# Made rows written over their rows, GpSimd's mask steps in quarters, scaling in halves, and new tables of turns

**Trace summary.** The page is one execution under the profiler, slowest core; times in us unless marked ns, Lnnn a source line. Parts: engine busy times, 40 slices in busy tenths (PEclk is TensorE's granted clock), DMA queues, the critical chain, the costliest instruction groups (busy, mean ns, idle before and its releaser), DMA issues. The chain is left out here.

```text
span 1253.0 us, 28475 instructions
## 1 busy us (share of the span) xinstructions
PE 1100.1 (88%) x10976; PEld 807.9 (64%) x10976; DVE 784.9 (63%) x2241; ACT 627.9 (50%) x1383; POOL 446.4 (36%) x849
## 2 busy tenths in 40 slices
...
GB/s 273 44 2 110 206 261 207 228 191 128 178 161 82 14 140 181 107 73 1 3 2 1 2 58 337 16 10 162 61 145 66 190 151 9 2 150 76 204 286 154
...
## 3 DMA queue, kind: packets, MB, share of 16 engines
...
## 5 line engine op out<-in xcount | busy, mean ns | idle before, releaser
L3174 POOL DMA_INDIRECT L3f_rows<-xn,slabG x64 | 63.1, 986 | 105.4 <-DVE slabG L3049 81.3
L1953 DVE TENSOR_REDUCE slabA<-bank 128x2 f32<-128x512 f32 x128 | 79.0, 682 | 9.2 <-PE bank L1824 9.0
L2587 DVE TENSOR_REDUCE slabB<-bank 128x1 f32<-128x512 f32 x128 | 78.5, 679 | 2.9 <-PE bank L2410 2.9
L3091 DVE TENSOR_TENSOR slabG<-bank,slabG 128x256 f32<-128x256 f32 x48 | 20.1, 420 | 89.3 <-ACT slabG L3152 89.3
L1050 ACT ACTIVATE slabA<-bank,slabA 128x128 f32<-128x128 f32 x184 | 52.6, 372 | 36.2 <-PE bank L943 36.2
L2438 PE MATMUL bank<-slabW,slabB 128*64 128x256 f32 x256 | 69.0, 392 | 0.0
L2022 ACT ACTIVATE slabE<-bank 128x512 f32<-128x512 f32 x112 | 58.6, 614 | 14.7 <-PE bank L1863 14.3
L943 PE MATMUL bank<-slabA 128*128 128x128 f32 x368 | 53.6, 292 | 12.5 <-DMA slabA<-e_w_dram 11.9
...
L1380 PE MATMUL bank<-slabC,slabB 128*128 128x128 f32 x448 | 58.9, 288 | 3.9 <-DVE slabE L1686 3.4
L1218 POOL DMA_INDIRECT L0f_rows<-xn,slabA x32 | 31.6, 989 | 80.0 <-DVE slabA L1195 65.0
L1380 PEld LDWEIGHTS bank<-slabC,slabB 128*128 128x128 f32 x448 | 56.4, 204 | 4.6 <-DVE slabE L1686 3.6
...
## 6 DMA issues: line engine op xcount, KB each, us to landing
...
```

The source lines that it names most:

```text
L1953: V.tensor_reduce(nmx[:, :, c, 32 * j + HD:32 * j + HD + 1], b.ap.rearrange("p (i s) -> p i s", i=2), AX.X, ALU.max, negate=True).then_inc ...
L2587: V.tensor_reduce(nmx[:, i, 64 * e + k:64 * e + k + 1], b.ap, AX.X, ALU.max, negate=True).then_inc(*dve.tell(*b.read))
L3174: G.indirect_dma_start(sent[u % 2][r], bass.IndirectOffsetOnAxis(ap=to[u % 2][:, k, 2 * t + r:2 * t + r + 1].bitcast(U32), axis=0), xn[:, ...
```

**Timings so far.**

- median of 3 runs: 1262.39 us (1260.57 to 1263.97)
- profiled execution: 1254.32 us, with a span of 1253.0 us
- PE busy: 1100.1 us, 88%
- DVE busy: 784.9 us, 63%
- ACT busy: 627.9 us, 50%
- POOL busy: 446.4 us, 36%
- first stage L0f: blocks from about 138 to 192 us and 220 to 286 us
- GpSimd's masks for L2x: 338.88 to 358.6 us

**Reference program.**

```python
# L0f: two experts of eight for each token
probs = softmax(x @ router_w.T + router_b)
topk_w, topk_idx = top_k(probs, 2)
topk_w = topk_w / sum(topk_w)
h = gelu(x @ w1[e].T + b1[e], approximate=False)
y = h @ w2[e].T + b2[e]
out = sum over the two experts of topk_w * y

# L1f: one expert of seven routed (the eighth choice gives nothing), and a shared one
out = 2.0 * p * ((x @ Wu[e]) * silu(x @ Wg[e])) @ Wd[e] + swiglu(x, Wu_s, Wg_s, Wd_s)

# L2x: the mask is 8 x 256 integers
scores = where(mask == 0, -1e9, q @ k.T / sqrt(8))
out = softmax(scores) @ v

# L3x: queries and keys of 8 heads of 64 are scaled to length one
q, k = q / norm(q), k / norm(k)
```

**Patch.** Three edits are made. The made rows of L0f and L1f go into the block of `rowsb` that they came from, so that the three buffers and the waits for their stores go; the rows of the next unit are loaded behind the stores of the last. GpSimd's long mask steps in L2x are done in quarters, and its scaling steps in L3x in halves. The tables of turns of all engines are laid anew. Of the tables only the first lines of the DMA queue's are shown; in the others most layers' entries keep their order and neighbouring entries are exchanged throughout.

```diff
-+L0f +L1x L0f.0*28 L0f.1*9 L0f.0*10 L3x.0 L0f.0*3 L0f.1*15 +L1f L0f.1*13 +L2f L0f.1*4 L1f.0*9 +L2x L1f.0*20
-L1f.1*16 L3x.1 L1f.1*13 L2f.0 +L3x L3x.2 L3x.3 L3x.4 L3x.5 +L3f L3f.0*23 L3x.6 L3f.0*5 L3x.7 L3f.0*2 L3f.1*19
...
++L2f +L0f +L1x L0f.0*36 L0f.1*9 L0f.0 +L1f L0f.0*4 L0f.1*24 L3x.0 L0f.1*8 L1f.0*9 +L2x L1f.0*20 L1f.1*29 L3x.1
+L2f.0 +L3x L3x.2 L3x.3 +L3f L3f.0 L3x.4 L3f.0*20 L3x.5 L3x.6 L3f.0*10 L3f.1*21 L3f.0 L3f.1*2 L3x.7 L3f.1*9
...
@@ -848,7 +847,7 @@
             b1 = lambda n, c: ring[n % 4][:, 2 * F + c:2 * F + c + 1]
             b2 = lambda n: ring[n % 4][:, 2 * F + FB:]
             rowsb = cut([P, NB, P])
-            rowsT, hb, yb = [cut([P, P]) for _ in range(2)], [cut([P, F]) for _ in range(2)], [cut([P, P]) for _ in range(3)]
+            rowsT, hb = [cut([P, P]) for _ in range(2)], [cut([P, F]) for _ in range(2)]
             got = cut([P, K, TU, P])
             rt = Route(N, E, K, NB, E - 1, cut)
             wr, br = keep([P, E]), keep([P, TU * E])
@@ -871,14 +870,14 @@
                 def tokens(h):
                     bs = slice(HALF * h, min(HALF * (h + 1), NB))
                     if u:
-                        sync.wait_ge(*banks(N, u - 1, "bT", bs.stop - 1).full)
+                        sync.wait_ge(sem(f"l0f_stored{h}"), 16 * (bs.stop - bs.start) * u)
                     Y.dma_start(rowsb[:, bs, :], sent[u].rearrange("(b p) d -> p b d", p=P)[:, bs, :]).then_inc(
                         sem(f"l0f_rows{h}"), 16)
 
                 def store(b):
-                    n = u * NB + b
                     sync.wait_ge(*banks(N, u, "y", b).read)
-                    Y.dma_start(made_rows[u][b * P:(b + 1) * P, :], yb[n % 3]).then_inc(sem(f"l0f_stored{n % 3}"), 16)
+                    Y.dma_start(made_rows[u][b * P:(b + 1) * P, :], rowsb[:, b, :]).then_inc(
+                        sem(f"l0f_stored{b // HALF}"), 16)
 
                 yield from nothing(u, 8)
                 experts = rt.experts_of_blocks(u)
@@ -992,9 +991,7 @@
                 def evict(b):
                     k, n = banks(N, u, "y", b), u * NB + b
                     dve.wait_ge(*k.full)
-                    if n > 2:
-                        dve.wait_ge(sem(f"l0f_stored{n % 3}"), 16 * (n // 3))
-                    V.tensor_tensor(yb[n % 3], k.ap[:, 0:P], b2(n), ALU.add).then_inc(*dve.tell(*k.read))
+                    V.tensor_tensor(rowsb[:, b, :], k.ap[:, 0:P], b2(n), ALU.add).then_inc(*dve.tell(*k.read))
 
                 for b in range(NB):
                     if b:
@@ -1060,9 +1057,8 @@
                 yield from nothing(u, 7)
                 yield from nothing(u, NB)
                 yield from nothing(u, 4)
-                for i in range(3):
-                    n = (u + 1) * NB - 1
-                    pool.wait_ge(sem(f"l0f_stored{i}"), 16 * ((n - i) // 3 + 1))
+                for h in range(2):
+                    pool.wait_ge(sem(f"l0f_stored{h}"), 16 * (HALF, NB - HALF)[h] * (u + 1))
                 if u:
                     pool.wait_ge(*done(N, u - 1))
                 rt.fetch(u, made_rows[u], got, rt.to)
@@ -1260,7 +1256,7 @@
             win = loaded("moe1", 2)
             rt = Route(N, E, 1, NB, E - 2, cc)
             rowsb, rowsT = slab["D"].cut([P, NB, P]), [cc([P, P]) for _ in range(2)]
-            hb, yb = [cc([P, F]) for _ in range(2)], [cc([P, P]) for _ in range(3)]
+            hb = [cc([P, F]) for _ in range(2)]
             got = cc([P, 1, TU, P])
             sent, made_rows = [routed_rows[N, u] for u in range(2)], [routed_made[N, u] for u in range(2)]
 
@@ -1283,14 +1279,14 @@
                 def tokens(h):
                     bs = slice(h * NB // 2, (h + 1) * NB // 2)
                     if u:
-                        sync.wait_ge(*banks(N, u - 1, "bT", bs.stop - 1).full)
+                        sync.wait_ge(sem(f"l1f_stored{h}"), 16 * (bs.stop - bs.start) * u)
                     Y.dma_start(rowsb[:, bs, :], sent[u].rearrange("(b p) d -> p b d", p=P)[:, bs, :]).then_inc(
                         sem(f"l1f_rows{h}"), 16)
 
                 def store(b):
-                    n = u * NB + b
                     sync.wait_ge(*banks(N, u, "y", b).read)
-                    Y.dma_start(made_rows[u][b * P:(b + 1) * P, :], yb[n % 3]).then_inc(sem(f"l1f_stored{n % 3}"), 16)
+                    Y.dma_start(made_rows[u][b * P:(b + 1) * P, :], rowsb[:, b, :]).then_inc(
+                        sem(f"l1f_stored{b // (NB // 2)}"), 16)
 
                 yield from nothing(u, 8)
                 if u:
@@ -1505,11 +1501,9 @@
                     A.activation(rowsT[n % 2], k.ap[:, 0:P], ACT.Copy).then_inc(*act.tell(*k.read))
 
                 def made(b):
-                    k, n = banks(N, u, "y", b), u * NB + b
+                    k = banks(N, u, "y", b)
                     act.wait_ge(*k.full)
-                    if n > 2:
-                        act.wait_ge(sem(f"l1f_stored{n % 3}"), 16 * (n // 3))
-                    A.activation(yb[n % 3], k.ap[:, 0:P], ACT.Copy).then_inc(*act.tell(*k.read))
+                    A.activation(rowsb[:, b, :], k.ap[:, 0:P], ACT.Copy).then_inc(*act.tell(*k.read))
 
                 turned(0)
                 for b in range(NB):
@@ -1533,9 +1527,8 @@
                 yield from nothing(u, 6 + NB)
                 yield
                 yield
-                for i in range(3):
-                    n = (u + 1) * NB - 1
-                    pool.wait_ge(sem(f"l1f_stored{i}"), 16 * ((n - i) // 3 + 1))
+                for h in range(2):
+                    pool.wait_ge(sem(f"l1f_stored{h}"), 16 * (NB // 2) * (u + 1))
                 if u:
                     pool.wait_ge(*done(N, u - 1))
                 rt.fetch(u, made_rows[u], got, rt.back)
@@ -1773,6 +1766,7 @@
                     lane.wait_ge(*done(N, u - 2))
 
             early[N] = lambda: set_up()
+            quarters = lambda n: [slice(k * n // 4, (k + 1) * n // 4) for k in range(4)]
 
             def on_pe(u):
                 z = sets[u % 2]
@@ -1902,21 +1896,26 @@
                 by_batch = lambda a: a.rearrange("p (b s) -> p b s", b=B)
                 pool.wait_ge(*win)
                 G.memset(nmx, 0.0).then_inc(*pool.step())
-                G.tensor_scalar(keepr, mri, 0.0, None, ALU.is_equal).then_inc(*pool.step())
+                for cols in quarters(TILES * P):
+                    G.tensor_scalar(keepr[:, cols], mri[:, cols], 0.0, None, ALU.is_equal).then_inc(*pool.step())
                 pool.settle()
                 count, n = by_batch(keepr), S
                 while n > 1:
                     n //= 2
                     less = by_batch(mri.bitcast(F32))[:, :, 0:n]
-                    G.tensor_tensor(less, count[:, :, 0:n], count[:, :, n:2 * n], ALU.add).then_inc(*pool.step())
+                    for b in quarters(B) if n > S // 4 else (slice(0, B),):
+                        G.tensor_tensor(less[:, b, :], count[:, b, 0:n], count[:, b, n:2 * n], ALU.add).then_inc(
+                            *pool.step())
                     pool.settle()
                     count = less
                 for k, factor in enumerate((NEG, float(HD) ** -0.5)):
                     G.tensor_scalar(flag[:, k, :], count[:, :, 0], S - 0.5, factor, ALU.is_lt,
                                     ALU.mult).then_inc(*pool.step())
                 pool.settle()
-                G.tensor_tensor(by_batch(negr), by_batch(keepr), flag[:, 0, :].unsqueeze(2).to_broadcast([P, B, S]),
-                                ALU.mult).then_inc(*pool.tell(masks_made, 1))
+                for b in quarters(B):
+                    G.tensor_tensor(by_batch(negr)[:, b, :], by_batch(keepr)[:, b, :],
+                                    flag[:, 0, b].unsqueeze(2).to_broadcast([P, B // 4, S]), ALU.mult).then_inc(
+                        *(pool.tell(masks_made, 1) if b.stop == B else pool.step()))
                 pool.settle()
                 for z in sets:
                     G.memset(z["V"], 0.0).then_inc(*pool.step())
@@ -2541,9 +2540,12 @@
 
             def scale(lane, u, n, tells):
                 raw = by_head(sets[u % 2]["raws"][n])
-                lane.eng.tensor_tensor(raw, raw,
-                                       rk[:, 8 * n:8 * n + 8].unsqueeze(2).to_broadcast([P, H, HD]),
-                                       ALU.mult).then_inc(*tells)
+                for k in range(2 if lane is pool else 1):
+                    hs = slice(4 * k, 4 * k + 4) if lane is pool else slice(0, H)
+                    part = raw[:, hs, :]
+                    lane.eng.tensor_tensor(part, part, rk[:, 8 * n + hs.start:8 * n + hs.stop].unsqueeze(2).to_broadcast(
+                        [P, hs.stop - hs.start, HD]), ALU.mult).then_inc(
+                        *(tells if hs.stop == H else lane.step()))
 
             def on_dve(u):
                 if u == 0:
```

More of the change, by code:

```diff
@@ L34 @@
[L34 to L43, removed]
@@ L64 @@
-L3f.0*9 L3x.4*2 L3x.5*2 L3f.1*9 L3x.6*2 L3x.7*2 L3f.2*9 L3f.3*9
```

(83 more changed lines are left out.)

94 lines of the change are left out of this document (19 added, 75 removed).

**After the run.** Run time went down by 1.0%.

The changed kernel takes 1247.76 us as the median of ten runs (1244.04 to 1252.76), the kernel before 1261.04 us (1256.47 to 1268.59). The ratio is 0.9899, with a 95% interval of 0.9873 to 0.9925. A repeat beside the experiments gave 1249.90 us against 1260.52 us, 0.9914 (0.9888 to 0.9940). Each ratio is estimated from the runs of both kernels with its interval, and it need not be the quotient of the two medians beside it.

A forecast was written before the change was run, and what follows sets the result against it. TensorE was taken to be held by waits for expert weights behind evictions that wait for stores, and by VectorE behind GpSimd's masks. 1262.4 - 7 - 3 gave about 1252 us, range 1240 to 1264.

The forecast's parts named there:

- The made rows: First expert stage: evictions no longer wait for stores, weight loads issue up to 2 us earlier; 7 of 11.9 us gained.
- The masks in quarters: GpSimd's masks: quarters let VectorE in between, against a 3.96 us VectorE pair and TensorE's 3.36 us wait; 3 us gained.
- The scaling in halves: GpSimd's scaling steps: splitting them in halves was taken to gain nothing.
- The new tables: All engines' orders: they shift everything behind the change by some microseconds either way; no term in the sum.
- worse tables behind the expert layers: Behind the expert stages, a misplaced entry holds everything: the 10 us lost and more, about 1268 us; chance of slower 0.12.

**Why the prediction's total held and its main term did not.**

The total was right: 1252 us was forecast and 1247.76 us measured, within 1240 to 1264, and 1249.90 us in a repeat. That it fits so well is luck: the largest term came to nothing, and two others were larger than the sum had them. The main cause of the gain is that GpSimd's mask steps are done in quarters. With these steps whole again the changed kernel took 1258.09 us, against 1260.61 us before the change, so that most of the gain was gone.

**The made rows were to give 7 us, and gave nothing that can be seen.** The step that failed was that an eviction that no longer waits for a store lets weights arrive earlier, so that TensorE's 11.9 us of waits for expert weights shrink to about 5 us, and that every microsecond of this reaches the end of the kernel. With the made rows alone the kernel took 1260.04 us against 1259.26 us (ratio 0.9993, 0.9970 to 1.0015), and the whole change without them took 1250.03 us against 1249.90 us with them.

The step failed in three places. First, the 41.1 us of waits for stores were idle time of VectorE, and much of it was there before the store mattered: with the edit alone VectorE waited as long for TensorE's sums (40.3 us in the first unit's 23 blocks, before 37.5 us for stores). Before an eviction at 165.19 us VectorE was idle for 2.10 us, but the sums that it needed were done only 1.34 us before it started, so that the load behind it could not be issued 2 us earlier. Second, with the old tables of turns the loads of 578 KB landed later after their issue: 5.4 us in place of 4.9 us in these blocks, at 246 GB/s in place of 244, and TensorE waited for weights 10.7 us there, before 9.4 us. Third, with the new tables the waits for weights did shrink, from 11.0 us without the made rows to 5.7 us with them in the first unit, but TensorE then waited for the rows of the second unit, which GpSimd had not yet scattered, 15.28 us in place of 12.98 us, and the stage ended no earlier (the last addition to x starts at 329.3 us, against 328.2 us without the made rows). This third reading rests on single profiles, and no run moved the scatter.

Why the loads landed later with the old tables stays open. That the DMA engines' rate is the limit is not shown: the kernel before moved 257 GB/s from 155 to 186 us and 320 GB/s from 744 to 775 us. Lighter weights or a longer ring of buffers were not tried.

**The masks in quarters were to give 3 us, and are the main cause.** The mechanism was right: VectorE is held by long GpSimd steps and TensorE waits behind it. The split steps alone gave 3.3 us (1255.96 against 1259.26, ratio 0.9974, 0.9950 to 0.9999). Under the new tables they are worth more. With the masks and the scaling whole the changed kernel takes 1257.02 us, against 1249.90 us for the whole change, which is 7.1 us. With the masks alone whole it takes 1258.09 us, and with the masks in quarters and the scaling whole 1250.53 us: 7.6 us by the medians, 3.9 us by the ratios to before (0.9969 and 0.9938). In the mean of the profiles with the new tables, the stretch in which the masks are made is 6.5 us shorter with quarters.

The term was sized on the order before the change, and on one of its two waits: TensorE's wait of 3.36 us ended before the VectorE pair that was named with it began, and the pair, which took 3.96 us, held another of 3.40 us. The new order puts that pair beside GpSimd's first mask steps. With the masks and the scaling whole it is held there for 7.71 us, and TensorE waits 6.22 us; in the changed kernel the pair takes 0.96 us and TensorE's one wait for VectorE is 3.26 us. From 340 to 360 us TensorE is busy for 14.16 us with the masks whole, and for 17.32 us with the masks in quarters and the scaling whole. The granted clock, a mean over its two levels of 1.2 and 2.4 GHz, is 0.83 there in the first and 0.91 in the second.

**The scaling in halves was taken as nothing, and nothing of it can be seen.** With it whole again the median is 1250.53 us, 0.9938 of before, where the whole change stood at 0.9914 and 0.9899. The intervals overlap, so that a gain of a few microseconds is not excluded.

**The new tables were given no term, only some microseconds either way, and are worth some microseconds beside the other edits.** Alone they gave a ratio of 0.9993 (0.9970 to 1.0016). All edits with the old tables gave 0.9959, and with the new 0.9914 in the repeat, which is 5.7 us more (0.0045 x 1260), though on another chip. The profiles show that the tables lose 3 to 5 us around the masks. Their mean has the part behind the expert layers about 4 us shorter, but profiles with the same tables and masks differ there by up to 7.5 us. How much the tables bring by themselves, and how much only with the quarters, these intervals of 3 us each way cannot settle; nor was it tried which of the five tables it is.

The way in which it could have come out slower, worse tables behind the expert layers, did not come about: that part of the kernel takes 709.5 to 714.0 us in seven profiles with the new tables, and 712.5 to 720.0 us in four with the old.

The lock that holds VectorE is in the Trainium skill, page "SBUF — State Buffer", section "SBUF: two separate sides": the port pair that VectorE and GpSimd share "is an exclusive lock, not a bandwidth split", held for a whole instruction by whoever starts first, and only some VectorE instructions need it. The traces here agree: a VectorE instruction over two columns that starts within a GpSimd step of 5.40 us lasts 1.70 us, up to the step's end, while a multiplication of 128 x 512 that reads its sums from a bank runs in 0.69 us within the same step.
